# Transposing the gated retention with the DMA engines in a block of retention attention and feed-forward

### What is the reference?

```python
mod = (_silu(c) @ wmod).reshape(8, 6, 1, -1)        # sa, ca, ga, sb, cb, gb
ga = (2 * (ga >= 0) - 1) * jnp.maximum(jnp.abs(ga), 0.25)     # gb likewise
h = _layernorm(x) * (1 + ca) + sa                   # x: 8 x 2048 x 1024
# retention, 8 heads of 128:
scores = jnp.einsum('bhnd,bhmd->bhnm', h @ Wq, h @ Wk) / np.sqrt(DH)   # by head
ret = jnp.einsum('bhnm,bhmd->bhnd', scores * decay, h @ Wv)            # causal decay
ret = (ret - mean) * jax.lax.rsqrt(var + EPS)       # per token and head
x = x + ga * (silu(h @ W_G) * ret @ W_O)
h = _layernorm(x) * (1 + cb) + sb
hidden = h @ W1 + b1
imag = w_imag * sin(theta + hidden * 0.1)
q = hidden + (cos(theta) * w_real + sin(theta) * w_imag) * imag * 0.1
x = x + gb * (relu(q) @ W2 + b2)
```

### What does the change do?

The transposition on TensorE and the copy on ScalarE are taken out. ScalarE issues, in the place of its copy, one DMA transposition from `retn` to `gatedT` for each chunk, after the gating of the chunk, the transposition of the chunk before, and the last read of the destination half. Its completion count is 16 instead of 1. The waits for `trb` and for `retn` are on other events accordingly.

```diff
-            def gated_transposes(c):
-                t = c % 2
-                for h in range(H):
-                    if h % 4 == 0:
-                        e.wait_ge(*m.at("gated", (c, h // 4)))
-                    mm = e.transpose(trb[:, h * 128:(h + 1) * 128],
-                                     retn[:, t * 1024 + h * 128:t * 1024 + (h + 1) * 128], id_bf[:, :])
-                mm.then_inc(*m.up("gt_mm", c))
...
-                    if s == 6 and g >= 1:
-                        e.wait_ge(*m.at("gT", c0 - 2))
-                        gated_transposes(c0 - 1)
-                    elif s == 5 and g == 1:
+                    if s == 5 and g == 1:
...
                         else:
-                            e.wait_ge(*m.at("gT", c0 - 1))
+                            e.wait_ge(*m.at("hT", ("ln1", g, 1)))
...
-                    elif s == 19:
-                        ln = ("ln1", g + 1) if g + 1 < NG else ("ln2", 0)
-                        e.wait_ge(*m.at("hT", ln + (1,)))
-                        gated_transposes(c0)
...
-                    if n == 5:
-                        e.wait_ge(*m.at("gT", 14))
-                        gated_transposes(15)
...
-            def gated_evac(c):
-                e.wait_ge(*m.at("gt_mm", c))
+            def gated_transpose(c):
+                p = c % 2
+                e.wait_ge(*m.at("gated", (c, 1)))
+                if c >= 1:
+                    e.wait_ge(*m.at("gT", c - 1))
                 if c >= 2:
                     e.wait_ge(*m.at("wo_mm", (c - 2, 1)))
-                e.activation(gatedT[:, (c % 2) * 1024:(c % 2 + 1) * 1024], trb[:, :], AF.Copy
-                             ).then_inc(*m.up("gT", c))
+                e.dma_start_transpose(
+                    gatedT[:, p * 1024:(p + 1) * 1024].rearrange("p (b r) -> p b r", r=128),
+                    retn[:, p * 1024:(p + 1) * 1024]).then_inc(*m.up("gT", c, 16))
...
                 if c >= 2:
-                    e.wait_ge(*m.at("gt_mm", c - 2))
+                    e.wait_ge(*m.at("gT", c - 2))
                 elif c == 0:
                     e.wait_ge(*m.at("phase_done"))
```

More of the change, by code:

```diff
@@ L624, in tensor_program @@
                     if tau + 1 < NG and f == 14:
-                        e.wait_ge(*m.at("gT", 15) if tau == 0 else m.at("hT", ("ln2", tau, 1)))
+                        e.wait_ge(*m.at("hT", ("ln2", tau, 1)))
                         ln_transposes("ln2", tau + 1, 0)
@@ L750, in scalar_program @@
                         if s == 6 and g >= 1:
-                            gated_evac(c0 - 1)
+                            gated_transpose(c0 - 1)
                         k_evac(g, s - 4)
@@ L779, in scalar_program @@
                     elif s == 19:
-                        gated_evac(c0)
+                        gated_transpose(c0)
             for n in range(NSTEP + LAG):
@@ L784, in scalar_program @@
                     if n == 5:
-                        gated_evac(15)
+                        gated_transpose(15)
                     if tau + 1 < NG and f == 14:
```

### What does the profiler show before the change?

How to read it: one execution, slowest core, us unless ns; L and a number is a source line. 1 busy time by engine, 2 the same in 40 slices (tenths; PEclk the granted TensorE clock), 3 DMA queues, 4 the chain that set the end, 5 groups by cost and what they waited for, 6 DMA issues and landing times.

```text
span 952.5 us, 17717 instructions; the slowest of 8 cores (944.9 to 952.5 us)
## 1 busy us (share of the span) xinstructions
PE 807.0 (85%) x5846; PEld 550.5 (58%) x5936; DVE 539.8 (57%) x1332; ACT 307.7 (32%) x663; POOL 272.1 (29%) x339
## 2 busy tenths in 40 slices
PE   0033655989999999999978999999999999999996
PEld 0032424556767575767546666666666666666663
DVE  0710237879779746575634564745647465574655
ACT  0010222334463515353413333243423434333221
POOL 1774221132232303335820040502305031050510
PEclk9999979899999989999998999999999999999998
DMA  8609965445353102527994010100001000010001
GB/s 205 220 1 155 176 134 138 135 126 178 78 146 111 24 1 36 99 45 110 166 173 85 1 45 2 45 2 14 32 2 45 2 23 24 1 45 1 34 13 44
DMA packets 29320, 69.47 MB, mean 73 GB/s; under 512 B 4144, under 2 KB 4272, under 8 KB 28208
## 3 DMA queue, kind: packets, MB, share of 16 engines
q0 software_dynamic: 16128, 29.37, 19.7%
q1 hardware_dynamic: 13104, 38.98, 12.7%
HBM read 89.30 MB, written 8.39 MB: 103 GB/s over the span
## 4 chain that ended last, share of the span: by engine, by line
PE 76%; DMA 8%; DVE 6%; POOL 5%; issue 3%; ACT 1%; SPq 1%; DVEq 0%; POOLq 0%; ACTq 0%
PE dense L637 23%; PE ret L656 11%; PE score L656 11%; PE dense L442 10%; PE dense L429 9%; PE dense L455 6%; DMA wg_bf<-L_attn_W_G 3%; DMA wk_bf<-L_attn_Wk 2%; DMA gkcol_sb<-gkcol 2%; PE trb L467 1%; DVE osb L1064 1%; POOL qp_t L268 1%; DVE retn L936 1%; PE ret L500 1%; PE ret L504 1%
## 5 line engine op out<-in xcount | busy, mean ns | idle before, releaser
L637 PE MATMUL dense<-h,w1q 128*128 128x256 bf16 x2048 | 265.9, 273 | 7.6 <-DVE tb L1045 7.6
L637 PEld LDWEIGHTS dense<-h,w1q 128*128 128x128 bf16 x2048 | 200.1, 98 | 81.8 <-issue 8.1
L796 ACT ACTIVATE sinb<-dense,betac 128x256 bf16<-128x256 f32 x256 | 121.6, 475 | 305.6 <-PE dense L637 297.3
L1045 DVE SCALAR_TENSOR_TENSOR tb<-sinb,acol,dense 128x256 f32<-128x256 bf16 x256 | 122.0, 476 | 168.6 <-ACT sinb L796 168.5
L656 PE MATMUL score<-w2q,actb 128*128 128x512 bf16 x477 | 146.1, 379 | 10.2 <-DVE osb L1064 6.3
L656 PE MATMUL ret<-w2q,actb 128*128 128x512 bf16 x489 | 147.7, 380 | 1.2
L1051 DVE TENSOR_SCALAR actb<-tb,b1c 128x256 bf16<-128x256 f32 x256 | 111.1, 434 | 28.2 <-DVE tb L1045 0.9
L409 POOL TENSOR_TENSOR osb<-osb,gbb 128x512 f32<-128x512 f32 x28 | 35.5, 1267 | 308.4 <-DVE osb L1064 306.3
L656 PEld LDWEIGHTS ret<-w2q,actb 128*128 128x128 bf16 x512 | 50.2, 98 | 59.4 <-issue 0.6
L429 PE MATMUL dense<-h,wq_bf 128*128 128x256 bf16 x512 | 60.9, 281 | 18.9 <-DMA wq_bf<-L_attn_Wq 18.3
L442 PE MATMUL dense<-wg_bf,h 128*128 128x512 bf16 x248 | 62.0, 390 | 11.9 <-DMA wg_bf<-L_attn_W_G 11.5
(11 more groups left out here) (114 smaller groups left out, 904.4 us busy)
## 6 DMA issues: line engine op xcount, KB each, us to landing
ring<-L_wmod SPq DMA_DIRECT2D x32, 512.0 KB, 5.4
wms<-L_wmod SPq DMA_DIRECT2D x8, 1024.0 KB, 7.3
w1q<-L_ffn_W POOLq DMA_DIRECT2D x32, 256.0 KB, 10.5
w2q<-L_ffn_W POOLq DMA_DIRECT2D x32, 256.0 KB, 18.3
OUT<-osb SPq DMA_DIRECT2D x32, 256.0 KB, 2.0
xbf<-L_attn_X POOLq DMA_DIRECT2D x16, 256.0 KB, 5.9
ring<-L_attn_W_O SPq DMA_DIRECT2D x8, 512.0 KB, 4.5
wq_bf<-L_attn_Wq POOLq DMA_DIRECT2D x8, 256.0 KB, 10.4
```

The source lines that it names most:

```text
L637: mm = e.matmul(b[:, 0:256], w1q[f // 8][:, dk * 1024 + (f % 8) * 128: dk * 1024 + (f % 8 + 1) * 128], h2[tau % 2][:, dk * 256:(dk + 1) * ...
L796: e.activation(sinb[:, (n % 4) * 256:(n % 4 + 1) * 256], bank("t", n)[:, 0:256], AF.Sin, bias=betac[:, f:f + 1], scale=0.1).then_inc(*m.up ...
L1045: e.scalar_tensor_tensor(t_, sinb[:, (n % 4) * 256:(n % 4 + 1) * 256], acol[:, f:f + 1], bank("t", n)[:, 0:256], ALU.mult, ALU.add).then_i ...
```

### How long did it take before?

| | |
|---|---|
| time, median of 3 runs | 952.93 us (952.24 to 955.46) |
| profiled execution: its time, span of the slowest core | 954.01 us, 952.5 us |
| spans of the 8 cores | 944.9 to 952.5 us |
| TensorE busy | 807.0 us, 85% of the span |
| VectorE busy | 539.8 us, 57% |
| ScalarE busy | 307.7 us, 32% |
| GpSimd busy | 272.1 us, 29% |
| share of TensorE in the chain that ended last | 76% |
| share of DMA waits in that chain | 8% |

### What was expected?

The prediction took TensorE to bound the attention groups, with the 16 added transfers expected to land in time. It summed 952.9 - 5.9 (transposition blocks removed) + 1 (lost at the last chunk) = 948 us, range 943 to 968.

### Did it help?

New time over old: 1.0076, so slower.

The kernel takes 960.06 us in the median of 4 runs (959.65 to 963.16), beside 953.12 us of the kernel before in the same runs (952.24 to 955.46). The ratio is 1.0076, with a 95% interval of 1.0048 to 1.0104: slower by about 7 us.

A forecast was written before the change was run, and what follows sets the result against it.

The forecast's parts named there:

- TensorE sets the pace in the attention groups: Attention groups: the chain is TensorE work almost without a gap; each of two transposition blocks per group costs 0.45 us.
- 13 x 0.45 = 5.9 us: Gain from blocks taken off TensorE: of 16, the first three or so, at 145 to 225 us, bring little.
- a transfer has 26 us in the groups: Attention groups: the odd chunk's result, ready at about 302 us, is read at 328.22 us, so its transfer has 26 us.
- the last one lands in time with perhaps 1 us lost: Last chunk, where the queues are full: the transfer is expected in time, with perhaps 1 us lost.
- under 10 us: Estimated landing time of one 256 KB transfer alone on another queue, from the page's uncrowded loads of 5.4 to 5.9 us.
- the row of 256 KB loads that took 20.1 us: Plain 256 KB transfers, many in flight on full queues: 20.1 us from issue to landing, mostly queueing behind each other.
- the 5.4 us behind it: Lower end of the 5.4 to 5.9 us of the page's uncrowded loads, the basis for under 10 us.
- a time to the last transfer alone, 14 us: End of the groups: the last chunk's transfer has 14 us, from 473.36 us to its read at 487.68 us.
- ScalarE's own time for issuing: Before a group's third k copy: 1.02 us free, about 3 us more before three result banks run out; assumed below that.
- The way that the forecast named to the slower side: Small elements: over 20 us each or ScalarE held; some 3 us per group, 10 us at last chunk, about 980 us; slower 0.28.

### Why was the prediction wrong?

The main cause of the measured outcome: the last two DMA transpositions, of chunks 14 and 15, are issued where the loads of the feed-forward weights fill the DMA queues. There each takes turns with the loads packet by packet, and at 1,056 packets it lands after 19.7 and 17.2 us in place of 3.1 us in quiet stretches; one waits for the other, and TensorE waits 10.3 us for them on the slowest core and then runs two products at a fallen clock. From the first product with W1 to the last with W_O the kernel needs 41.7 us in place of 29.0 us, which is more than the 4.1 us that the attention groups gain. With these two chunks back on TensorE the kernel took 950.6 us (ratio to before 0.9955); with only these two on the DMA engines it took 969.2 us (1.0157).

- That TensorE sets the pace in the attention groups, and that blocks taken off it come back as time: right. The forecast was 13 x 0.45 = 5.9 us. On cores with the same granted clock it is 5.2 us (261.9 to 256.7 us from the first W_O product to the first W1 product, clock 1.00 in all stretches; 263.6 to 258.3 us where one stretch reads 0.92). In the medians of the cores 4.1 us of it is left, and more cores show a fallen clock between 195 and 210 us (six of eight read 0.77 or 0.89, before one of eight); with the last two chunks back on TensorE two of eight do, and the medians gain 4.8 us.
- That a transfer has 26 us in the groups and lands within it: right. Transfers there took 3.1 to 10.8 us, and 18.9 us for chunk 13 in the crowd, and TensorE waited for none of these. For chunk 13 the room was just enough: up to 21.1 us of about 25 us, in the kernel with fourteen transfers.
- That the last one lands in time with perhaps 1 us lost: this step failed, and it turned the sign. The forecast took a transfer alone on its queue for one of the uncrowded loads, "under 10 us", although it had the row of 256 KB loads that took 20.1 us in the same stretch. It put that down to their queueing behind each other. The transposing transfer has a queue of its own, with nothing ahead of it, and still took 17 to 20 us: from 464 to 476 us the engines took 938 packets of the loads and 927 of the transfer, and it has 1,056, where a 256 KB load has 144. (The bound for a transfer alone held, at 3.1 us, though the 5.4 us behind it was of loads of 512 KB.) With three of the eight groups of weight loads left out the two transfers took 3.1 and 4.6 us at the same place, and the kernel 949.2 us.
- In the same step, the forecast gave a time to the last transfer alone, 14 us. The change makes the second wait for the landing of the first, so what counts is their sum: issued at 458.5 us, landed at 495.5 us, where the kernel before read the last block at 487.7 us. With that wait taken off the kernel took 957.0 us (1.0026), so the series costs about 5 us of the loss.
- The wait costs more than itself. On the slowest core the product behind it took 3.3 to 3.4 us in place of 1.89 us, 2.9 us for two waits; the forecast had no term for it. On four of the eight cores only the second product was slow.
- That ScalarE's own time for issuing, which the forecast couldn't bound, stays below about 4 us (1.02 us at no cost and 3 us more before the result banks run out): right. It is 1.28 us in the median and 2.3 us at most, about that of the copy it replaces, and off the path. What holds ScalarE longer is the waits ahead of an issue: 10.1 us once, the issue counted in, for the chunk before, while TensorE stood at the same landing; and in the groups 17.6 us in six gaps, issues again counted in, that end with the product with W_O, the reader of the destination half. TensorE waited for none of these six.
- The way that the forecast named to the slower side was that the transposition moves small elements and so lasts over 20 us each time or holds ScalarE that long, for 980 us. Half of it is what happened. The small pieces do make the transfer slow, 17 to 20 us, but only where it shares the engines with other loads: alone the same 1,056 packets take 3.1 us, and the time was lost at the last two chunks and not in every group.

The Trainium skill says on the page "DMA: Bandwidth & Descriptors", section "Issuing engines are not separate DMA queues", that transfers from ScalarE, SyncE and GpSimd end up on the same 16 engines and interleave there; this trace agrees (3.1 us alone, 17.2 to 19.7 us beside GpSimd's loads). The same page says in "Queues, rings and completion order" that each engine takes turns between the queues by packets; this trace agrees, in the packets that the profile counts (938 and 927 of the two queues from 464 to 476 us).

### What carries over to other kernels?

Judge a transfer by the stretch in which it is issued, not by its median: the same 256 KB took 3.1 us in quiet queues and up to 21 us beside bulk loads, even from a queue of its own. Beside a full queue count its packets and not its bytes: here some 80 per us went through, so the 1,056 small ones count as much as seven loads of the same size. Where a transfer takes the place of engine work, go through every instance for the time between its issue and its reader, and add up those that wait for each other; here 14 of 16 had room and gave 0.45% (950.6 beside 954.5 us), and the two at the boundary took all of it and more. A mixed form, DMA where there is slack and TensorE where there is none, keeps the gain.

### What did the runs show of the hardware?

A transposing transfer of 128 x 1024 bf16 from SBUF to SBUF lands 3.1 us after its issue when the queues are quiet, and costs ScalarE's queue 1.25 to 2.3 us, up to 4.1 us when another was in flight. It is cut into 1,056 packets, 1,024 of them of 256 B.

Two queues that both have work were served packet for packet, and not byte for byte: beside GpSimd's loads the transposing queue got 927 packets to their 938 (12 us, core 0), and 1,953 to 1,950 with two transfers in flight (24 us, core 5). The bytes of the same stretches stand 1 to 7. Two transfers of one queue overlapped by 8.4 us landed after 19.2 and 20.9 us, where they took 19.7 and 17.2 us one after the other. What sets the 80 packets per us, and why the first packet comes 3.9 and 4.9 us after the issue in the crowd and 1.2 us in quiet queues, was not settled.

The clock after an idle stretch of TensorE differs between cores with the same work. In the change, 195 to 210 us, TensorE stands 3.05 us for the scaled W_O weights on core 0 and on core 1 alike; the windows of core 0 and then of core 1 (busy us of TensorE, its weight loads, VectorE, ScalarE and GpSimd, then granted clock, DMA share, GB/s):

```profile
195.00:210.00 15.00, 11.90 (x66) 6.54 (x65) 9.33 (x32) 4.83 (x11) 4.02 (x5) 0.77 0.68 159
```

```profile
195.00:210.00 15.00, 12.00 (x95) 7.91 (x96) 11.67 (x39) 4.37 (x9) 4.37 (x6) 1.00 0.74 160
```

Core 0 is at the lower clock for part of it and core 1 is not. Such dips are in the profiled execution of every kernel here and fall on different cores from kernel to kernel, so which core is the slowest changes from kernel to kernel, and a stage is better compared between cores with the same clock readings.
